# A vision tower on eight cores: the fourth scores put ahead of the next step's maxima, and the last outputs gated on another engine

## The chip, the cores and the metric

The kernel runs on all 8 cores of one Trainium2 chip. Each core takes 8 of the 64 images, works alone (no core waits for another) and has its own engines: TensorE (PE), VectorE (DVE), ScalarE (ACT), GpSimd (POOL) and SyncE (SP), which issues most transfers. The metric is the device time in microseconds (us) of the slowest core; a measurement is the median over several executions.

## The reference

Patches are projected to tokens, one attention layer is added, and then eight more attention layers ("experts") all read the same normalised tokens; their outputs are weighted by a router that keeps the two best experts of each token, and summed.

```python
h = einsum('bnf,df->bnd', patches, W) + b          # 64 images x 36 tokens x 256
h = h + attention(layernorm(h))                    # 16 heads of 16, with rotary positions
x = layernorm(h)
gates = two best of softmax(router(x)), renormalised
for e in range(8):                                 # same x for each expert
    q, k, v = x@qW[e].T + qb[e], x@kW[e].T + kb[e], x@vW[e].T + vb[e]
    o = softmax(q@k.T / 4) @ v                     # per image and head, 36 x 36
    h = h + (o@oW[e].T + ob[e]) * gates[e]
```

## The kernel before

A core holds its 288 tokens as two chunks of 128 channels. The work is nine **steps**: step 0 is the attention layer, steps 1 to 8 are the experts (`LAST` is 8). A step has four **pairs** (`p` is 0 to 3) of two images each. The order on every engine is written out by hand as a Python list of calls; semaphores alone tie the engines together, and each engine works its own list strictly in order.

For one pair, the data goes round all engines:

- `maxima(s, p)` on PE (L454): bf16 products of queries and keys, into the PSUM tile `mxb`. It waits for masked keys (`k_prep`) when a step begins, and for `mxb` to be read.
- `reduce_max(s, p)` on VectorE (L989): two instructions, one for each half (`c` is 0, 1) of `mxb`, into `rowmax`.
- `spread_max(s, p)` on GpSimd (L1298): two instructions that put minus the maxima on diagonals, into `maxdiag`.
- `subtract_maxima(s, p)` on PE (L465): two products, one for each half, that write minus the maxima into `scb`; each waits for its half of `maxdiag`, and the first for the exponentials of the pair before.
- `scores(s, p)` on PE (L477): exact products of queries and keys, added to `scb`.
- `exps(s, p)` on ScalarE (L789), `values(s, p)` on PE (L511, and the sums of the exponentials, L499), `normalize(s, p)` on VectorE (reciprocal L1002, product L1015).

Between these, PE makes the next step's queries, keys and values from weights split into a high and a low part (`project_parts`, L333); ScalarE makes the high part and GpSimd the low part (`split_w`, L1289). At the end of a step (`p` is 3) PE turns the next step's values (`turn_v`, L405), half of which ScalarE copies (L780) and half VectorE (`copy_v`, L995), into `VP`; then PE runs the output product of the step before (`project_out`, L333), whose PSUM tiles are free once those copies are done.

GpSimd's list for pair `p` of step `s` begins with `spread_max(s, p + 1)`, or with `spread_max(s + 1, 0)` at the fourth pair. Behind it stand: two `split_w` at the fourth pair (in step 4 with an `add_out` ahead of them), one `split_w` at the first, `add_out` and `split_out_w` at the second, `split_values` at the third.

An expert's output leaves PSUM through `gate_out` on VectorE (L1038: bias and gate in one instruction), and `add_out` on GpSimd adds it to `h` (L1268). For step 8 the output product is cut in three parts (`LAST_PARTS`): half the tokens, a quarter, a quarter. The first is copied by ScalarE (L915), then gated and added by GpSimd (L1341, L1344); the others are gated and added by VectorE in `finish` (L1056, L1060). Three transfers then take `h` out, each when its part is added.

## Time and profile before

| | us |
|---|---|
| three runs | 192.66, 193.24, 195.54 |
| median | 193.24 |
| the profiled execution, whole | 192.29 |
| its span on the slowest core (core 4) | 189.7 |
| spans of the eight cores | 184.5 to 189.7 |
| PE busy | 169.6 (89%) |
| VectorE busy | 134.0 (71%) |
| GpSimd busy | 115.6 (61%) |
| ScalarE busy | 114.8 (61%) |

The profile is of the slowest core of one execution; its span runs from the first to the last instruction, and 2.6 us of the profiled execution's time lie outside it. Busy is time with an instruction at work. PE's instructions overlap in the records, so its share says little of how densely it works; the waits and the start times say more. The chain of work that ended last lies on PE for 63% of the span, on VectorE for 13% and on ScalarE for 8%.

### The profile page before, as it was taken

What the parts mean: (1) busy time and instruction counts of PE and PEld (TensorE: products, weight loads), DVE (VectorE), ACT (ScalarE), POOL (GpSimd) and SP (SyncE); (2) the same over time, 40 slices, a digit from 0 to 9 for tenths busy, and PEclk for the clock granted to TensorE, in tenths of its full rate; (3) what the DMA queues carried; (4) which work ended last, traced back from release to release, by engine and by line L of the source; (5) the groups of instructions that cost most, each with busy time, mean ns of one, the idle gap of its engine ahead of it and who ended that gap; (6) DMA issues with size and microseconds to landing.
All of it is one profiled execution on the core that took longest, in us unless ns stands there. A gap on an engine that the chain in (4) does not pass through costs nothing.

```text
span 189.7 us, 8996 instructions; the slowest of 8 cores (184.5 to 189.7 us)
## 1 busy us (share of the span) xinstructions
PE 169.6 (89%) x3952; PEld 138.2 (73%) x3952; DVE 134.0 (71%) x302; ACT 114.8 (61%) x247; POOL 115.6 (61%) x141
## 2 busy tenths in 40 slices
PE   6779997888989999999998998999999699998980
PEld 6769874567778776777786886778878578876670
DVE  0003776658436687999976789979989747999791
ACT  3013764845796699966777776579677807752220
POOL 8200355820222247758699889999969917954831
PEclk9999999999999999999999999999999969999996
DMA  5839980000000230320312331222321401220002
GB/s 116 239 89 247 282 342 9 5 5 0 3 0 3 66 107 12 106 59 19 100 59 70 59 87 59 59 62 46 99 59 59 90 3 35 65 61 3 3 3 62
DMA packets 7061, 13.54 MB, mean 71 GB/s; under 512 B 1256, under 2 KB 2800, under 8 KB 7024
## 3 DMA queue, kind: packets, MB, share of 16 engines
q1 hardware_dynamic: 6592, 12.09, 22.9%
q10 hardware_dynamic: 432, 0.88, 1.9%
q8 instruction: 31, 0.51, 1.1%
q14 instruction: 6, 0.05, 0.1%
HBM read 12.67 MB, written 0.30 MB: 68 GB/s over the span
## 4 chain that ended last, share of the span: by engine, by line
PE 63%; DVE 13%; ACT 8%; DMA 5%; issue 5%; POOL 3%; ACTq 1%; DVEq 0%; POOLq 0%
PE proj L333 27%; PE scb L477 7%; PE valb L511 5%; DMA xpix<-in_pixels 5%; PE scb L465 4%; PE valb L499 4%; ACT VP L780 4%; PE proj L405 4%; PE mxb L454 3%; DVE KM L980 3%; DVE rsum L1002 3%; DVE rowmax L989 3%; PE valb L333 2%; POOL maxdiag L1298 2%; PE valb L617 1%
## 5 line engine op out<-in xcount | busy, mean ns | idle before, releaser
L1298 POOL TENSOR_TENSOR maxdiag<-rowmax,ct 128x288 bf16<-128x288 f32 x72 | 48.1, 689 | 45.7 <-DVE rowmax L989 45.2
L1002 DVE RECIPROCAL rsum<-valb 128x144 f32<-128x144 f32 x35 | 36.8, 1050 | 4.5 <-PE valb L499 4.3
L789 ACT ACTIVATE probs<-scb 128x576 f32<-128x576 f32 x36 | 23.5, 654 | 26.7 <-PE scb L477 26.6
L989 DVE TENSOR_REDUCE rowmax<-mxb 128x8 f32<-128x288 f32 x72 | 29.5, 452 | 14.3 <-PE mxb L454 14.0
L333 PE MATMUL proj<-x_hi,w_hi 128*128 128x288 f32 x84 | 27.5, 327 | 0.9 <-ACT VP L780 0.5
L1289 POOL TENSOR_TENSOR w_lo<-wx,w_hi 128x512 fp32r<-128x512 f32 x21 | 26.5, 1278 | 0.6 <-ACT w_hi L760 0.5
L477 PE MATMUL scb<-QM,kf 32*36 32x72 f32 x1152 | 24.7, 222 | 0.3 <-issue 0.3
L333 PE MATMUL proj<-x_lo,w_hi 128*128 128x288 f32 x84 | 24.8, 295 | 0.0
L333 PE MATMUL proj<-x_hi,w_lo 128*128 128x288 f32 x84 | 24.6, 293 | 0.0
L980 DVE TENSOR_SCALAR KM<-kf,ct 128x288 bf16<-128x288 f32 x32 | 19.5, 651 | 4.6 <-ACT kf L727 3.8
L780 ACT ACTIVATE VP<-proj 36x256 f32<-36x256 f32 x48 | 19.1, 398 | 4.0 <-PE proj L405 3.4
L477 PEld LDWEIGHTS scb<-QM,kf 32*36 32x36 f32 x1152 | 19.2, 108 | 1.5 <-issue 1.1
L333 PEld LDWEIGHTS proj<-x_hi,w_hi 128*128 128x128 f32 x84 | 15.7, 187 | 5.8 <-issue 3.6
L465 PE MATMUL scb<-maxdiag,same_slot 128*128 128x288 bf16 x72 | 16.5, 296 | 3.3 <-POOL maxdiag L1298 2.4
L499 PE MATMUL valb<-probs,ct 128*32 128x144 f32 x280 | 16.7, 294 | 1.7 <-issue 1.7
L511 PE MATMUL valb<-probs,VP 128*32 128x36 f32 x1152 | 16.8, 201 | 0.3 <-DVE rvar L1125 0.3
L718 ACT ACTIVATE QM<-proj,qbm,ct 128x288 f32<-128x288 f32 (+1 forms) x32 | 16.6, 575 | 0.0
L511 PEld LDWEIGHTS valb<-probs,VP 128*32 128x32 f32 x1152 | 12.8, 111 | 4.2 <-ACT probs L789 1.1
L333 PEld LDWEIGHTS proj<-x_lo,w_hi 128*128 128x128 f32 x84 | 15.8, 188 | 0.1
L333 PEld LDWEIGHTS proj<-x_hi,w_lo 128*128 128x128 f32 x84 | 15.8, 188 | 0.0
L454 PEld LDWEIGHTS mxb<-KM,QB 32*64 32x64 bf16 x576 | 7.7, 104 | 9.3 <-issue 8.5
L454 PE MATMUL mxb<-KM,QB 32*64 32x72 bf16 x576 | 11.6, 197 | 1.9 <-issue 1.9
(167 smaller groups left out, 315.0 us busy)
## 6 DMA issues: line engine op xcount, KB each, us to landing
wx<-in_wqkv SPq DMA_DIRECT2D x15, 256.0 KB, 2.7
wx<-in_wqkv SPq DMA_DIRECT2D x3, 768.0 KB, 12.3
wo<-in_wout SPq DMA_DIRECT2D x8, 256.0 KB, 2.8
gate_all<-gate_dram SPq DMA_DIRECT2D x8, 144.0 KB, 3.8
w<-in_w_attn SPq DMA_DIRECT2D x2, 512.0 KB, 7.1
xpix<-in_pixels ACTq DMA_DIRECT2D x1, 432.0 KB, 9.9
tokw<-in_tok_W SPq DMA_DIRECT2D x1, 384.0 KB, 8.2
ct<-in_table SPq DMA_DIRECT2D x1, 375.0 KB, 10.0
```

The source lines that it names most:

```text
L333: last = mm(o, lhsT, rhs, start=(k == 0), stop=(k == len(pairs) - 1))
L454: last = mm(pair_columns(mxb[slot(j), c, 0:NH * T])[:, g, i], QB[at, s % 2, g, n], KM[at, s % 2, g, :, image(n)], start=True, stop=True)
L465: mm(scb[:, c, 0:NH * T], same_slot[:], maxdiag[:, k % 2, c].rearrange("p h t -> p (h t)"), start=True, stop=False)
L477: last = mm(pair_columns(scb[positions(j), c, 0:NH * T])[:, g, i], kf[at, s % 2, g, image(n)], QM[at, s % 2, g, :, image(n)], start=False, ...
L499: last = mm(o[tile(x, g), HT:2 * HT].rearrange("p (c i t) -> p c i t", c=KC, i=2), const("ones_slot"), probs[:, k % 2].rearrange("k c (g x ...
L511: last = mm(o[tile(x, g), image(2 * c + i)], VP[:, s % 2, 2 * p + i, g * HH + 2 * c + x].rearrange("k d j -> k (d j)"), probs[:, k % 2, c, ...
L780: last = act_f(dst, src, ACT.Copy)
L980: last = v.tensor_scalar(KM[:, s % 2, chunks, x, tokens], kf[:, s % 2, chunks, tokens], xmask[:, x:x + 1], None, ALU.mult)
L989: v.tensor_reduce(rowmax[:, k % 2, c], mxb[:, c, 0:NH * T].rearrange("p (h t) -> p h t", t=T), AX, ALU.max)\
L1002: v.reciprocal(rsum[:, k % 2], (bank[2] if at_end else valb[k % 2])[:, HT:2 * HT]).then_inc(S["rsum_ready"], 1)
L1289: g_.tensor_tensor(w_lo[:, t], wx[:, (s - 1) % WQ, t], w_hi[:, t], ALU.subtract).then_inc(S["w_lo_ready"], 1)
L1298: g_.tensor_tensor(maxdiag[:, k % 2, c], rowmax[:, k % 2, c].unsqueeze(2).to_broadcast([P, NH, T]), const("negdiag").unsqueeze(1).to_broad ...
```

## The change

It has four parts.

**Fourth pair.** In steps 2 to 7 (`KEYS_LATE`; 8 is `LAST`), `maxima(s + 1, 0)` no longer stands between `subtract_maxima(s, 3)` and `scores(s, 3)`, but behind `scores(s, 3)` and both `turn_v`. On VectorE, `reduce_max(s + 1, 0)` goes from ahead of the four copies of turned values to behind them. GpSimd's list is the same there.

**Step 8, pairs.** `maxima(8, p + 1)` now goes ahead of `subtract_maxima(8, p)`.

**Last outputs.** The outputs of steps 6 and 7 are no longer gated by VectorE. ScalarE copies them with the bias (`hold_out`) into a buffer that the pixels held, and GpSimd multiplies by the gate and adds (`add_held`): four instructions in place of `add_out`'s two. For step 6 they stand behind `spread_max(8, 1)`, where `add_out(6)` stood behind `spread_max(8, 2)`. The three parts of the last output product use three PSUM banks instead of two, so the third part no longer waits for the first to be copied.

**Steps 0 and 1.** `values(0, 1)` moves up by a pair, `normalize(0, 0)` ahead of `reduce_max(0, 3)`; on ScalarE the three high parts of step 2's weights move behind the load of the Sqrt table, and step 1's first value copies all go ahead of its first exponentials.

The diff, without the semaphore's name and unchanged lines:

```diff
+        held = xpix.rearrange("p (b c) n -> p b c n", c=KC)
...
+        LAST_BANKS = (0, 1, 3)
+        KEYS_LATE = range(2, LAST)
...
-                    wait(("out_added", u + 1))
+                    wait(("out_added", u + 1), v_free(0, 1))
...
-                    last = product(proj[k % 2][:, m * n:(m + 1) * n],
+                    last = product(bank[LAST_BANKS[k]][:, m * n:(m + 1) * n],
...
-                    if (s, p) != (0, PAIRS // 2):
+                    ahead = s == LAST or (s, p) == (0, PAIRS // 2)
+                    if not ahead:
                         subtract_maxima(s, p)
                     if p + 1 < PAIRS and not late_maxima:
                         maxima(s, p + 1)
-                    elif 1 <= s < LAST and p + 1 == PAIRS:
+                    elif 1 <= s < LAST and p + 1 == PAIRS and s not in KEYS_LATE:
                         maxima(s + 1, 0)
                     if (s, p) == (1, 0):
                         replicate(1, 1)
-                    if (s, p) == (0, PAIRS // 2):
+                    if ahead:
                         subtract_maxima(s, p)
                     scores(s, p)
                     for f in early.get(p, ()):
                         f()
+                    if p + 1 == PAIRS and s in KEYS_LATE:
+                        maxima(s + 1, 0)
                     if late_maxima:
                         maxima(s, p + 1)
-                    if p:
+                    if (s, p) == (0, 1):
+                        values(0, 0)
+                        values(0, 1)
+                    elif p and (s, p) != (0, 2):
                         values(s, p - 1)
                     elif s > 1:
                         values(s - 1, PAIRS - 1)
...
-            project_last_out(2, ("half_kept", 1))
+            project_last_out(2)
...
+            def hold_out(s, g):
+
+                act.wait_ge(S["out_done"], s * UNITS + g + 1)
+                act_f(held[:, s - LAST + 2, g], proj[g][:, 0:TOK], ACT.Identity, bias=obias[:, s - 1, g:g + 1], scale=1.0)\
+                    .then_inc(S["out_read"], 1)
...
-            attend(0, {0: [lambda: keep_vt(0, 1)], 1: [lambda: copy_v(0, 1), lambda: split_w(2, 0)],
-                       2: [lambda: split_w(2, 1)], 3: [lambda: split_w(2, 2)]})
+            attend(0, {0: [lambda: keep_vt(0, 1)], 1: [lambda: copy_v(0, 1, (0,))], 2: [lambda: copy_v(0, 1, (1,))]})
             load_table(ACT.Sqrt)
+            split_w(2, 0)
+            split_w(2, 1)
             square(1, 0)
             root(1, 0)
+            split_w(2, 2)
...
-            copy_v(1, 0, (0,))
+            copy_v(1, 0)
             attend(1, {
-                0: [lambda: copy_v(1, 0, (1,)), lambda: keep_q(1, 1), lambda: keep_k(1, 1), router_bias,
+                0: [lambda: keep_q(1, 1), lambda: keep_k(1, 1), router_bias,
                     lambda: keep_q(2, 0), lambda: keep_k(2, 0)],
...
-            for s in range(2, STEPS):
+            for s in range(2, LAST):
                 if s == 3:
                     keep_first_out(0)
                 if s == 4:
                     keep_second_out(0)
                 attend(s, work_of(s))
-
-            act.wait_ge(S["out_added"], LAST * UNITS)
+            hold_out(LAST - 2, 0)
+            hold_out(LAST - 2, 1)
+            attend(LAST, {1: [lambda: hold_out(LAST - 1, 0)], 2: [lambda: hold_out(LAST - 1, 1)]})
+
             act.wait_ge(S["out_done"], LAST * UNITS + 1)
             for m in range(KC):
-                last = act_f(gated[:, m, half(0)], proj[0][:, m * HALF:(m + 1) * HALF], ACT.Identity,
+                last = act_f(held[:, 2, m, half(0)], proj[0][:, m * HALF:(m + 1) * HALF], ACT.Identity,
...
-                    dve.wait_ge(S["out_added"], LAST * UNITS)
+                    dve.wait_ge(S["out_added"], (LAST - 2) * UNITS)
                 part, n = LAST_PARTS[k], LAST_PARTS[k].stop - LAST_PARTS[k].start
                 for m in range(KC):
-                    last = v.scalar_tensor_tensor(out=gated[:, m, part], in0=proj[k % 2][:, m * n:(m + 1) * n],
+                    last = v.scalar_tensor_tensor(out=gated[:, m, part], in0=bank[LAST_BANKS[k]][:, m * n:(m + 1) * n],
                                                   scalar=obias[:, LAST - 1, m:m + 1], in1=gate_all[:, LAST - 1, part], op0=ALU.add, op1=ALU.mult)
                 last.then_inc(S["out_read"], 1)
                 dve.wait_ge(S["out_read"], (LAST - 1) * UNITS + k)
+                if k == 1:
+                    dve.wait_ge(S["out_added"], LAST * UNITS)
...
-                    elif s < LAST:
+                    elif s < LAST and s not in KEYS_LATE:
                         reduce_max(s + 1, 0)
...
-                    if p == 0 and s == LAST:
-                        gate_out(s - 2, 0)
-                        gate_out(s - 2, 1)
...
-                if s == LAST:
-                    work[2].append(lambda: gate_out(s - 1, 0))
...
                         work[p] += [lambda: copy_v(s + 1, 0), lambda: copy_v(s + 1, 1)]
+                        if s in KEYS_LATE:
+                            work[p].append(lambda: reduce_max(s + 1, 0))
                     work[p].append(lambda p=p: normalize(s, p - 1))
-                if s == LAST:
-                    work[3].append(lambda: gate_out(s - 1, 1))
...
+            normalize(0, 0)
             reduce_max(0, 3)
-            normalize(0, 0)
...
+            def add_held(s):
+                b = held[:, s - LAST + 2]
+                pool.wait_ge(gate_loaded[s - 1], 16)
+                for g in range(KC):
+                    pool.wait_ge(S["out_read"], (s - 1) * UNITS + g + 1)
+                    g_.tensor_tensor(b[:, g], b[:, g], gate_all[:, s - 1], ALU.mult).then_inc(S["held_gated"], 1)
+                    pool.wait_ge(S["held_gated"], (s - LAST + 2) * UNITS + g + 1)
+                    pool.wait_ge(S["out_added"], (s - 1) * UNITS + g + 1)
+                    g_.tensor_tensor(h[:, g], b[:, g], h[:, g], ALU.add).then_inc(S["out_added"], 1)
...
-                    if s > 3 and p == (3 if s == 4 else 1):
+                    if 3 < s < LAST and p == (3 if s == 4 else 1):
                         add_out(s - 2)
+                    if s == LAST and p == 0:
+                        add_held(s - 2)
...
-            add_out(LAST - 1)
-
-            first = gated[:, :, half(0)]
+            add_held(LAST - 1)
+
+            first = held[:, 2, :, half(0)]
```

PE at the end of step 5, a step like steps 2 to 7 (`mxb<-KM,QB` is `maxima`, `scb<-QM,kf` is `scores`, `proj<-ct,VT` is `turn_v`). Before:

```order
L465 MATMUL scb<-maxdiag,same_slot 128x288 x2
L454 MATMUL mxb<-KM,QB 64x2x36 x16
L477 MATMUL scb<-QM,kf 36x2x36 x16
L405 MATMUL proj<-ct,VT 100x128 x8
L511 MATMUL valb<-probs,VP 32x36 x16
```

and with the change:

```order
L469 MATMUL scb<-maxdiag,same_slot 128x288 x2
L481 MATMUL scb<-QM,kf 36x2x36 x16
L409 MATMUL proj<-ct,VT 100x128 x8
L458 MATMUL mxb<-KM,QB 64x2x36 x16
L515 MATMUL valb<-probs,VP 32x36 x16
```

The maxima of the next step moved past the scores and the turned values; what stands behind them is the same.

VectorE at the same place (`rowmax<-mxb` is `reduce_max` of the next step's first pair, `VP<-proj` are the copies, then comes `normalize` of the third pair). Before:

```order
L989 TENSOR_REDUCE rowmax<-mxb 128x8 x2
L995 COPY VP<-proj 36x2x128 x4
L1002 RECIPROCAL rsum<-valb 128x144
L1015 TENSOR_TENSOR OT<-valb,rsum 128x2x72
L1038 SCALAR_TENSOR_TENSOR gated<-proj,ct,gate_all 128x288
```

and with the change:

```order
L1015 COPY VP<-proj 36x2x128 x4
L1009 TENSOR_REDUCE rowmax<-mxb 128x8 x2
L1022 RECIPROCAL rsum<-valb 128x144
L1035 TENSOR_TENSOR OT<-valb,rsum 128x2x72
L1058 SCALAR_TENSOR_TENSOR gated<-proj,ct,gate_all 128x288
```

The row maxima now stand behind all four copies.

GpSimd in step 8 and the tail (`maxdiag<-rowmax,ct` is `spread_max`, two instructions for each pair; `o_lo` is the last `split_values` of step 7; the six are those of pairs 0, 1 and 2 of step 8). Before:

```order
L1283 TENSOR_TENSOR o_lo<-OT,o_hi 128x576
L1298 TENSOR_TENSOR maxdiag<-rowmax,ct 128x288 x6
L1268 TENSOR_TENSOR h<-gated,h 128x288 x2
L1298 TENSOR_TENSOR maxdiag<-rowmax,ct 128x288 x2
L1268 TENSOR_TENSOR h<-gated,h 128x288 x2
```

and with the change:

```order
L1310 TENSOR_TENSOR o_lo<-OT,o_hi 128x576
L1325 TENSOR_TENSOR maxdiag<-rowmax,ct 128x288 x4
L1299 TENSOR_TENSOR xpix<-xpix,gate_all 128x288
L1302 TENSOR_TENSOR h<-xpix,h 128x288
L1299 TENSOR_TENSOR xpix<-xpix,gate_all 128x288
L1302 TENSOR_TENSOR h<-xpix,h 128x288
L1325 TENSOR_TENSOR maxdiag<-rowmax,ct 128x288 x4
```

Four instructions on step 6's output now stand ahead of `spread_max(8, 2)`, where two stood behind it.

## Rows read from the trace of the kernel before

**Rows 1.** Waits of PE: line, releaser, total us, times, longest us.

```profile
PE scb L465 <- POOL maxdiag L1298: 2.4, 6, 0.9
PE mxb L454 <- issue: 1.9, 3, 0.7
PE valb L499 <- issue: 1.7, 1, 1.7
```

**Rows 2.** Timeline, end of step 5: start us, us, engine, line, operation, xcount [idle <-releaser].

```profile
132.87 0.32 PE L454 MATMUL mxb<-KM,QB 32*64 32x72 bf16 x16
133.03 0.67 PE L477 MATMUL scb<-QM,kf 32*36 32x72 f32 x32
133.63 1.08 PE L405 MATMUL proj<-ct,VT 128*100 128x128 f32 x8
133.92 1.30 POOL L1298 TENSOR_TENSOR maxdiag<-rowmax,ct 128x288 bf16<-128x288 f32 x2
134.31 1.78 DVE L995 COPY VP<-proj 36x256 f32<-36x256 f32 x4 [0.17 <-PE proj L405]
135.17 2.53 POOL L1289 TENSOR_TENSOR w_lo<-wx,w_hi 128x512 fp32r<-128x512 f32 x2
...
137.54 0.67 PE L477 MATMUL scb<-QM,kf 32*36 32x72 f32 x32
...
141.03 0.67 PE L477 MATMUL scb<-QM,kf 32*36 32x72 f32 x32
```

**Rows 3.** Timeline, step 8, second pair: row maxima to scores.

```profile
171.25 0.82 DVE L989 TENSOR_REDUCE rowmax<-mxb 128x8 f32<-128x288 f32 x2 [0.32 <-PE mxb L454]
171.86 1.30 POOL L1298 TENSOR_TENSOR maxdiag<-rowmax,ct 128x288 bf16<-128x288 f32 x2 [3.22 <-DVE rowmax L989]
...
173.60 0.67 PE L477 MATMUL scb<-QM,kf 32*36 32x72 f32 x32
```

**Rows 4.** Timeline of PE, end of step 3: the maxima of step 4.

```profile
101.16 0.32 PE L454 MATMUL mxb<-KM,QB 32*64 32x72 bf16 x16 [0.71 <-issue]
```

**Rows 5.** Timeline, from the end of step 4 into step 5.

```profile
118.31 0.81 DVE L989 TENSOR_REDUCE rowmax<-mxb 128x8 f32<-128x288 f32 x2
120.31 1.57 POOL L1268 TENSOR_TENSOR h<-gated,h 128x288 f32<-128x288 f32 x2
121.84 2.51 POOL L1289 TENSOR_TENSOR w_lo<-wx,w_hi 128x512 fp32r<-128x512 f32 x2
122.38 0.67 PE L477 MATMUL scb<-QM,kf 32*36 32x72 f32 x32
123.66 0.40 PE L333 MATMUL proj<-x_hi,w_hi 128*128 128x288 f32 x1
124.56 0.31 PE L333 MATMUL proj<-x_hi,w_hi 128*128 128x288 f32 x1
```

**Rows 6.** Timeline, steps 0 and 1: a weight copy, and two products of PE.

```profile
34.20 0.63 ACT L760 ACTIVATE w_hi<-wx 128x512 fp32r<-128x512 f32 x1
53.75 1.25 PE L333 MATMUL proj<-xn,wx 128*128 128x144 f32 x8 [0.58 <-ACT VP L780]
55.88 0.40 PE L333 MATMUL proj<-x_hi,w_hi 128*128 128x288 f32 x1
```

**Rows 7.** Timeline, step 8, third pair, and the tail.

```profile
176.48 0.67 PE L477 MATMUL scb<-QM,kf 32*36 32x72 f32 x32
...
184.04 1.11 PE L333 MATMUL proj<-OT,wo 128*128 128x72 f32 x8 [0.45 <-ACT gated L915]
184.13 0.79 POOL L1341 TENSOR_TENSOR gated<-gated,gate_all 128x288 f32<-128x288 f32 x1 [0.83 <-ACT gated L915]
184.16 0.92 DVE L1060 TENSOR_TENSOR h<-gated,h 128x144 f32<-128x144 f32 x1
...
185.71 0.31 DVE L1060 TENSOR_TENSOR h<-gated,h 128x144 f32<-128x144 f32 x1
```

**Rows 8.** Stretches: us; busy (x) PE, PEld, DVE, ACT, POOL; PEclk, DMA, GB/s.

```profile
150.00:156.20 6.20, 4.54 (x64) 3.50 (x56) 2.89 (x6) 1.53 (x4) 2.64 (x3) 0.72 0.15 45
```

More of the change, by code:

```diff
@@ L188, in build @@
             "r_done r_ready rmean_done rcentered rsquared rvar_done rvar_kept root_step rdiag_ready rrep_done r_normed r_relu "
-            "logit_done gstep gexp top_ready gates_step gates_ready gtr_copied gate_stored first_gated second_gated last_sums half_kept half_gated half_added out_stored").split()}
+            "logit_done gstep gexp top_ready gates_step gates_ready gtr_copied gate_stored first_gated second_gated last_sums held_gated half_kept half_gated half_added out_stored").split()}
         TOK_GROUPS = ((0, 1), (1, 3), (3, FC))
```

## The prediction

> **What bounds the kernel now.** I read the waits of PE first, then the timeline of all engines where a step ends, then step 8 and the tail. The waits [rows 1] show PE held up little: six times for GpSimd's `maxdiag`, 2.4 us in all, three times ahead of the maxima, 1.9 us, and once, 1.7 us, with no releaser. The timeline puts the six in steps 0 and 8. So in steps 2 to 7 PE sets the pace, and what VectorE and GpSimd do lies beside it. The timeline at the end of step 5 [rows 2] shows how close beside. The scores of two pairs follow each other by 141.03 - 137.54 = 3.49 us. In that time the row maxima, `maxdiag` and the low weight parts must be through, each on an engine that works its list in order. The reader is to see two things: the first `maxdiag` of the next step (133.92) starts long before PE uses it, and right behind it GpSimd starts two weight parts (135.17) that cost 2.53 us.
>
> **The change part by part.** All times are of the profiled execution, 192.29 us; the median of the three runs, 193.24, is 0.95 above it.
>
> *Fourth pair.* Call T the start of the turned values on PE. Without the maxima ahead (133.03 - 132.87 = 0.16 us) T comes 0.16 earlier [rows 2]. From T to the next step's first scores PE has 137.54 - 133.63 = 3.91 us of work, and with the maxima now in between 4.07. What VectorE and GpSimd need meanwhile: the copies start 0.68 after T (134.31 against 133.63) and take 1.78. The row maxima used to be done before them; now they start at T + 2.46. How long from there to the scores is seen in step 8, where nothing else was in the way [rows 3]: 173.60 - 171.25 = 2.35. So the scores can start at T + 4.81, and PE waits 4.81 - 4.07 = **0.74**.
>
> The delay goes on in GpSimd's list. The first `maxdiag` starts 171.86 - 171.25 = 0.61 after the row maxima [rows 3], at T + 3.07; the next instruction follows after 135.17 - 133.92 = 1.25, the two weight parts take 2.53 [rows 2], so `spread_max` of the second pair starts at T + 6.85. From its start to the scores it is 173.60 - 171.86 = 1.74 [rows 3], T + 8.59. PE, with the 0.74, would be there at T + 4.07 + 0.74 + 3.49 = T + 8.30: another **0.29**. The third and fourth pairs have no such pair of weight parts ahead. So a step's end costs 1.03. It counts for the ends of steps 2, 3, 5 and 6: **+4.1**. The end of step 7 needs no second term, as no weights are left to split, and its first falls where PE waits for `maxdiag` in step 8 anyway [rows 3]: 0, at most 0.74. Only the value copies and what they free get earlier, and nobody waits for them in these steps.
>
> What is gained is the wait ahead of step 4's maxima, which the scores no longer stand behind: **-0.7** [rows 4].
>
> *The end of step 4* is not like the others. VectorE's timeline has no gap ahead of the row maxima at 118.31 [rows 5]; that is where it now starts the copies; the row maxima follow at 118.31 + 1.78 = 120.09, the scores 2.35 later, at 122.44 against 122.38. The waits of PE in this place thus bring nothing. GpSimd starts its first `maxdiag` at 120.09 + 0.61 = 120.70, and at 121.95 `add_out`, which takes 121.84 - 120.31 = 1.53. The first weight part ends at 123.48 + 1.27 = 124.75, the second at 126.0 (2.51 for both). PE wants the first at 123.66 and the second at 124.56. It waits 1.1, then (with that) 0.35: **+1.5**.
>
> *Step 8.* GpSimd's `spread_max(8, 1)` starts at 171.86 and ends at 173.16 [rows 3]. Behind it now stand four instructions of `add_held(6)`. No row has `add_held`; the same shape, a multiplication by the gates, takes 0.79 [rows 7], so they take 3.2, and `spread_max(8, 2)` starts at 176.3. The scores follow 1.74 later, at 178.1 instead of 176.48: **+1.6**. Nothing behind it makes this good, since PE's list is in order. ScalarE's two `hold_out` lie ahead of exponentials whose scores PE has not made yet: 0.
>
> *Tail.* PE's last product waited 0.45 for ScalarE's copy [rows 7]. With a third bank it does not; it then waits for VectorE's last normalisation, which stands just before. Bounds 0 and -0.45; I take **-0.3**, as VectorE is also rid of a gate there. The last VectorE add took 0.31, while the same add beside GpSimd's multiplication took 0.92 (184.16, 184.13) [rows 7]. I count 0.31: GpSimd's last pair of instructions hangs on the first part of the output, and two parts follow on PE.
>
> On this the Trainium skill, "SBUF — State Buffer", section "SBUF: two separate sides", says that a VectorE instruction with two SBUF inputs and a GpSimd instruction take a shared port pair in turn, each for its whole length. The 0.92 agrees. By that rule the last add would take 0.6 more if GpSimd's instructions came to lie beside it.
>
> *Steps 0 and 1.* The three weight copies moved on ScalarE are 0.63 each [rows 6]; they leave the exponentials' way, and land where ScalarE waits for PE and VectorE. The product at 53.75 waited 0.58 for a value copy [rows 6]; with both copies first that goes, but two products on, at 55.88, PE takes queries that ScalarE keeps only behind the same copies and exponentials, so the wait moves there. Bounds: -0.6 if the whole wait is saved, +0.6 if one weight copy lands ahead of step 1's norm. I take **-0.1**.
>
> Sum: 4.1 - 0.7 + 1.5 + 1.6 - 0.3 - 0.1 = 6.1, and 192.29 + 6.1 = **198.4**.
>
> **The rivals.**
>
> *Only the first wait stays.* If GpSimd catches up on the weight parts (its list has gaps, as it waits for row maxima), the 0.29 and the 1.5 go: 6.1 - 4 x 0.29 - 1.5 = 3.4, **195.7**. For it: both are differences of long sums, and PE's first wait gives GpSimd time. Against it: I counted that time already. 17%.
>
> *The clock falls in step 8.* The one long wait of PE, 1.7 [rows 1], stood before a stretch at a mean granted clock of 0.72 of 2.4 GHz over 6.2 us [rows 8]; at 1.2 GHz for part of it, that is 3.5 us at half speed. The wait in step 8 has about the same length (1.6). If it ends the same way, PE loses up to half of 3.5 us: **200.1**. Against: there the engine had stood quite still, here it waits in two pieces. 13%.
>
> *The chain fits after all: not slower.* The place is the stretch from T to the next scores. The price of 0.74 hangs on the copies' 1.78 lying between turned values and row maxima. Should the chain be shorter than PE's 4.07 us, by copies that overlap with the maxima's start or a faster start of GpSimd, all four 1.03 and the 1.5 go, and with them only gains stay: -0.7, the 0.7 ahead of step 5's maxima (the longest of the three [rows 1]), -0.1, with +1.6 and -0.3 at the end: 192.1. It decides at 0.74 less than I read. Every engine's order speaks against it. 10%.
>
> *The shared port.* With the last add beside GpSimd, 198.4 + 0.6 = 199.0. 5%.
>
> *As summed.* 55%. That the change does less than it says is excluded by the order of each engine; it does more than its words, as the table names steps 2 to 7.
>
> **How the numbers follow.** The predicted time is the likeliest, 198.4. The range is 194.6 to 200.6: down to the first rival with the bounds of the small terms (-0.6 and -0.45), up to the clock case with the +0.6. It leaves out the case that fits and a little at either end. 2% of 193.24 is 3.9 us, about what a measurement of this kernel can tell from no change. Slower by more than 2% means over 197.1: nearly all of the sum as stated, the clock and the port, a small part of the first rival, 0.69. Faster by over 2% (under 189.4) would need the fitting chain and cheap GpSimd work in step 8: 0.05. Within 2%: 0.26.
>
> **What would show it.** In the profile after, PE should wait for `maxdiag` at the first and second pair of steps 3 to 7 (about 0.7 and 0.3), and over 1 us for `w_lo` at the start of step 5; the waits for PE's maxima should shrink from 1.9 to that of step 1; PE should wait more than 1 us in step 8 for `maxdiag`, while GpSimd works on `xpix`; the last product should not wait for ScalarE. The prediction is wrong if the step ends show no new wait of PE, or if GpSimd's four instructions in step 8 end before PE's third pair.

## The result: slower by 2.4%, and the profile after

The changed kernel takes **197.6 us** in the median of five runs (196.43 to 197.88) against 192.9 (192.41 to 195.54), a ratio of 1.024 with a 95% interval of 1.020 to 1.028: clear of no change, with its lower end at the 2% line. The forecast was 198.4. The profiled execution of the change took 197.6 us, 5.3 more than that of before: its slowest core, 7, has a span of 195.5 against 189.7 (+5.8), and what lies around the span fell from 2.6 to 2.1.

From the page after: the span, the busy time by engine, the granted clock of PE in 40 slices, and the chain of waits by engine.

```profile
span 195.5 us, 9003 instructions; the slowest of 8 cores (191.4 to 195.5 us)
PE 174.1 (89%) x3952; PEld 140.9 (72%) x3952; DVE 133.0 (68%) x298; ACT 116.7 (60%) x251; POOL 118.5 (61%) x145
...
PEclk9999996999999999999999999999999999999998
...
PE 51%; DVE 19%; POOL 9%; ACT 8%; issue 5%; DMA 5%; ACTq 0%; POOLq 0%; DVEq 0%
```

PE does the same work, but holds 51% of the chain where it held 63; VectorE has 19 in place of 13 and GpSimd 9 in place of 3. The one dip of the clock while PE works lies in step 0, none in step 8. The waits of PE on core 7 (line, releaser, total us, times, longest) answer to [rows 1]:

```profile
PE scb L469 <- POOL maxdiag L1325: 4.5, 11, 0.9
PE mxb L458 <- issue: 1.6, 2, 1.1
PE proj L337 <- POOL w_lo L1316: 1.3, 2, 1.1
PE valb L616 <- POOL gates L1272: 1.1, 1, 1.1
```

Eleven waits for `maxdiag` where there were six, two for `w_lo` and a long one for the router's gates. The end of step 5 as the timeline of core 7 shows it (start us, us, engine, line, operation; it answers to [rows 2]):

```profile
140.62 1.08 PE L409 MATMUL proj<-ct,VT 128*100 128x128 f32 x8
141.31 1.77 DVE L1015 COPY VP<-proj 36x256 f32<-36x256 f32 x4 [0.89 <-PE proj L409]
141.63 0.32 PE L458 MATMUL mxb<-KM,QB 32*64 32x72 bf16 x16
143.11 0.82 DVE L1009 TENSOR_REDUCE rowmax<-mxb 128x8 f32<-128x288 f32 x2
143.71 1.29 POOL L1325 TENSOR_TENSOR maxdiag<-rowmax,ct 128x288 bf16<-128x288 f32 x2 [2.70 <-DVE rowmax L1009]
143.99 0.43 PE L337 MATMUL proj<-o_hi,wo_lo 128*128 128x288 f32 x2
144.52 0.28 PE L469 MATMUL scb<-maxdiag,same_slot 128*128 128x288 bf16 x1
144.96 2.52 POOL L1316 TENSOR_TENSOR w_lo<-wx,w_hi 128x512 fp32r<-128x512 f32 x2
145.06 0.30 PE L469 MATMUL scb<-maxdiag,same_slot 128*128 128x288 bf16 x1 [0.26 <-POOL maxdiag L1325]
145.44 0.67 PE L481 MATMUL scb<-QM,kf 32*36 32x72 f32 x32
...
147.43 1.30 POOL L1325 TENSOR_TENSOR maxdiag<-rowmax,ct 128x288 bf16<-128x288 f32 x2
```

With T = 140.62 the row maxima start at T + 2.49, `maxdiag` at T + 3.09, the scores at T + 4.82, the second pair's `spread_max` at T + 6.81; the forecast had 2.46, 3.07, 4.81 and 6.85. The maxima are on PE at 141.63, and VectorE comes to them 1.2 us after they end, since it copies. PE's wait is more than the 0.26 in the brackets: it lies ahead of both products on `maxdiag`. The first starts 0.53 after the start of the output products ahead of it, the second 0.54 after the first, where it was 0.27 and 0.13 before the change.

For the rest I read one number per pair of blocks: the time from the start of the previous pair's scores to that of this pair's, as a median over the eight cores. (The 4.20 for (0, 2) in the expectations of r5 and r11 leaves out one core, on which PE stops inside a pair's scores; over all eight it is 4.32.) It tells terms of 0.1 us apart, where the whole time moves by 1 us from run to run. (5, 1) is the second pair of step 5; "last add" is the time from the last scores to the end of VectorE's last add, "end" from there to the end of the span.

```
                before  after    r1     r2     r3     r4     r5     r9
(0,2)             3.18   4.32   4.07   4.03   4.44   4.06   3.18   4.16
(0,3)             2.29   2.02   2.02   2.02   2.02   2.02   2.30   2.02
(2,3)             4.56   4.47   4.63   4.47   4.47   4.47   4.48   4.34
(3,0)             4.52   5.79   4.52   6.18   5.79   5.79   5.79   5.79
(3,1)             3.57   3.86   3.57   3.70   3.49   3.86   3.86   3.86
(3,2)             4.41   4.90   4.41   4.41   4.25   4.90   4.90   4.90
(3,3)             4.48   3.60   4.47   3.55   3.55   3.55   3.67   3.66
(4,0)             4.54   5.46   4.54   6.20   5.46   5.46   5.46   5.33
(4,1)             3.48   3.80   3.48   3.48   3.75   3.73   3.81   3.97
(4,3)             4.51   3.57   4.51   3.67   3.57   3.57   3.57   3.56
(5,0)             5.06   6.19   5.06   6.17   6.19   6.19   6.19   5.65
(5,1)             3.67   5.24   3.67   3.51   3.67   5.24   5.23   5.23
(5,3)             3.49   3.33   3.49   3.33   3.33   3.33   3.33   3.33
(6,0)             4.52   5.45   4.52   6.17   5.45   5.45   5.46   4.93
(6,1)             3.48   3.73   3.48   3.48   3.49   3.73   3.73   3.73
(7,0)             5.07   5.46   5.10   6.18   5.46   5.45   5.46   4.93
(8,0)             4.52   5.30   4.71   6.36   5.30   5.30   5.30   4.98
(8,1)             2.63   2.04   2.02   2.02   2.03   2.03   2.04   2.05
(8,2)             2.88   4.50   4.51   4.51   4.51   3.11   4.50   4.48
last add          6.91   6.45   6.45   6.45   6.45   6.45   6.46   6.45
end               3.65   2.49   2.49   2.49   2.49   2.49   2.50   2.49
```

### The profile page after: what moved, and what is told of

Read it like the earlier page. It is cut to its first block, busy times and chain, and to the rows that moved or that the text cites. A ratio compares the mean times of both kernels' runs of the same rounds, so it can differ in the third digit from the quotient of the medians.

```text
span 195.5 us, 9003 instructions; the slowest of 8 cores (191.4 to 195.5 us)
## 1 busy us (share of the span) xinstructions
PE 174.1 (89%) x3952; PEld 140.9 (72%) x3952; DVE 133.0 (68%) x298; ACT 116.7 (60%) x251; POOL 118.5 (61%) x145
## 4 chain that ended last, share of the span: by engine, by line
PE 51%; DVE 19%; POOL 9%; ACT 8%; issue 5%; DMA 5%; ACTq 0%; POOLq 0%; DVEq 0%
PE proj L337 20%; PE scb L481 7%; DMA xpix<-in_pixels 5%; PE valb L515 5%; POOL maxdiag L1325 4%; DVE VP L1015 4%; PE scb L469 4%; DVE rowmax L1009 3%; PE valb L503 3%; ACT VP L790 3%; DVE rsum L1022 3%; PE mxb L458 2%; PE proj L409 2%; DVE KM L1000 2%; PE mxb L337 2%
## 5 line engine op out<-in xcount | busy, mean ns | idle before, releaser
L337 PE MATMUL proj<-x_hi,w_hi 128*128 128x288 f32 x84 | 27.7, 330 | 2.7 <-POOL w_lo L1316 1.3
L469 PE MATMUL scb<-maxdiag,same_slot 128*128 128x288 bf16 x72 | 17.7, 293 | 5.8 <-POOL maxdiag L1325 4.5
L515 PE MATMUL valb<-probs,VP 128*32 128x36 f32 x1152 | 17.5, 204 | 0.7 <-issue 0.5
L503 PE MATMUL valb<-probs,ct 128*32 128x144 f32 x280 | 16.7, 299 | 0.0
L515 PEld LDWEIGHTS valb<-probs,VP 128*32 128x32 f32 x1152 | 13.4, 114 | 3.4 <-DVE rvar L1142 0.3
L726 ACT ACTIVATE QB<-proj,ct 128x288 bf16<-128x288 f32 (+1 forms) x16 | 7.8, 487 | 12.4 <-PE proj L337 12.3
L469 PEld LDWEIGHTS scb<-maxdiag,same_slot 128*128 128x128 bf16 x72 | 5.8, 97 | 12.5 <-POOL maxdiag L1325 5.6
```

The source lines that it names most:

```text
L337: last = mm(o, lhsT, rhs, start=(k == 0), stop=(k == len(pairs) - 1))
L469: mm(scb[:, c, 0:NH * T], same_slot[:], maxdiag[:, k % 2, c].rearrange("p h t -> p (h t)"), start=True, stop=False)
L503: last = mm(o[tile(x, g), HT:2 * HT].rearrange("p (c i t) -> p c i t", c=KC, i=2), const("ones_slot"), probs[:, k % 2].rearrange("k c (g x ...
L515: last = mm(o[tile(x, g), image(2 * c + i)], VP[:, s % 2, 2 * p + i, g * HH + 2 * c + x].rearrange("k d j -> k (d j)"), probs[:, k % 2, c, ...
```

## The experiments

Each kernel is the changed one with one edit; ratios are to the kernel before, run on the same chip. The change itself stands at 1.024.

**r1: the fourth pair put back.**

```
-        KEYS_LATE = range(2, LAST)
+        KEYS_LATE = ()
```

> The changed kernel with the fourth pair of steps 2 to 6 as it was (maxima of the next step ahead of the scores, their row maxima ahead of the value copies); steps 0, 1 and 8 stay changed. Theory: the waits at the ends of these steps are the largest part of the loss. By the forecast's terms 4 x 1.03 + 1.5 - 0.7 = 4.9 us come back: 197.6 - 4.9 = 192.7, and PE waits for maxdiag only in steps 0 and 8. Rival: the ends of the steps are refunded by the shorter waits ahead of the maxima, and the loss sits in step 8 and in steps 0 and 1: 195.5 to 197.

191.55 us, ratio **0.9945** (0.990 to 0.999), 2.9% under the change. From (3, 0) to (7, 0) all times are back at those of before, within 0.03 us, (3, 2) too. The theory stands: the fourth pair is the loss, 5.7 us by the two ratios, where the theory had 4.9. What stays in r1 is a small gain.

**r2: the row maxima ahead of the copies on VectorE, PE's order kept.**

```
+                        if s in KEYS_LATE:
+                            work[p].append(lambda: reduce_max(s + 1, 0))
                         work[p] += [lambda: copy_v(s + 1, 0), lambda: copy_v(s + 1, 1)]
-                        if s in KEYS_LATE:
-                            work[p].append(lambda: reduce_max(s + 1, 0))
```

> The changed kernel with the order of PE kept, but on VectorE the row maxima of the next step ahead of the value copies. Theory of the forecast: the copies' 1.78 us ahead of the row maxima make PE's wait for maxdiag, and nobody waits for the copies; then 4 x 1.03 + 1.5 = 5.6 us go: about 192. Rival: VectorE has to do both between the turned values and the work behind them, so the wait only moves to the products that need the bank that the copies empty. In the trace of the change PE already waits 0.3 us for the copies at the end of step 4; row maxima that start 1.4 us after the turned values and take 0.82 put the copies some 1.5 us later, so PE would wait about 1.1 us at each of six step ends in place of 0.9 + 0.3: 197 to 198.5, with PE waiting for VP and not for maxdiag.

198.14 us, ratio 1.030 (1.023 to 1.037). The rival was right. Waits of PE, slowest core, and then the end of step 5 on core 2:

```profile
PE proj L337 <- DVE VP L1015: 6.1, 5, 1.3
PE scb L469 <- POOL maxdiag L1325: 2.7, 5, 0.9
```

```profile
137.55 0.82 DVE L1009 TENSOR_REDUCE rowmax<-mxb 128x8 f32<-128x288 f32 x2 [1.67 <-PE mxb L458]
138.41 1.77 DVE L1015 COPY VP<-proj 36x256 f32<-36x256 f32 x4
139.33 0.53 PE L337 MATMUL proj<-o_hi,wo_hi 128*128 128x288 f32 x2 [1.22 <-DVE VP L1015]
```

VectorE stands idle 1.67 for the maxima, PE then 1.22 for the copies. Late maxima leave VectorE two jobs for one place, and either order stops PE; with the copies first (6, 0) grows by 0.9, with the maxima first by 1.7 (to 6.17). The change's order of these two is the better one of a bad pair.

**r3: short weight parts.**

```
+                n = 32 if s > 3 and t < 2 else D
-                g_.tensor_tensor(w_lo[:, t], wx[:, (s - 1) % WQ, t], w_hi[:, t], ALU.subtract)
+                g_.tensor_tensor(w_lo[:, t, :, 0:n], wx[:, (s - 1) % WQ, t, :, 0:n], w_hi[:, t, :, 0:n], ALU.subtract)
```

> The changed kernel with GpSimd's two low weight parts at the ends of steps 2 to 6 cut to 32 of 256 columns (the other columns keep older values): their 2.5 us become about 0.6. Theory: the second pair's wait (0.25 to 0.32 us at four step ends) and the wait of over 1 us for w_lo at the start of step 5 go, the first pair's wait of 0.9 stays: 197.6 - 4 x 0.3 - 1.5 = about 195. Rival: GpSimd has time enough and the second pair waits because of VectorE: only the 1.3 us for w_lo go, 196.2. Second rival: the first pair's wait hangs on GpSimd too: under 194.

193.79 us, ratio 1.012 (1.007 to 1.018): 2.3 us less by the ratios, where the theory had 2.7. (3, 1) and (6, 1) go from 3.86 and 3.73 to 3.49 and (5, 1) from 5.24 to 3.67, about the times of before, while (6, 0) stays at 5.45. So the 0.29 and the 1.5 come from the weight parts, and the first wait does not. (4, 1) falls less than the theory says, from 3.80 to 3.75 in the median: three cores are at 3.49, and on the others PE stops for about 0.2 us ahead of that pair's maxima, with no releaser (0.19 on core 1). (3, 2) falls too, from 4.90 to 4.25; what the router has to do with the weight parts is told further below.

**r4: `add_held(6)` in halves.**

```
-                    if s == LAST and p == 0:
-                        add_held(s - 2)
+                    if s == LAST and p in (0, 1):
+                        add_held(s - 2, (p,))
```

> The changed kernel with add_held(6) in two halves on GpSimd, one behind spread_max(8, 1) and one behind spread_max(8, 2), in place of all four instructions behind spread_max(8, 1). Theory: each half is 1.6 us and fits between two pairs, so the wait of PE for maxdiag at the third pair of step 8 (0.93 + 0.26) goes: 197.6 - 1.6 = 196.0. Rival: the wait moves to the fourth pair, whose spread_max stands behind the second half: 197.2 to 197.6.

197.34 us, ratio 1.027 (1.020 to 1.034): the whole time shows nothing. The trace does; GpSimd on core 0 in step 8:

```profile
180.04 0.79 POOL L1299 TENSOR_TENSOR xpix<-xpix,gate_all 128x288 f32<-128x288 f32 x1
180.91 0.81 POOL L1302 TENSOR_TENSOR h<-xpix,h 128x288 f32<-128x288 f32 x1
181.67 1.30 POOL L1325 TENSOR_TENSOR maxdiag<-rowmax,ct 128x288 bf16<-128x288 f32 x2
182.92 0.80 POOL L1299 TENSOR_TENSOR xpix<-xpix,gate_all 128x288 f32<-128x288 f32 x1
```

Each half fits between two `spread_max`, (8, 2) falls from 4.50 to 3.11, and (8, 3) stays at 2.73. The median span over the cores is 191.7 against 194.1. But the slowest core sets the time, and here it took 195.1, 3.4 over the median (1.4 after the change): what the cores scatter is more than the edit.

**r5 and r6: steps 0 and 1 put back**, in r5 wholly, in r6 only this part:

```
-                    if (s, p) == (0, 1):
-                        values(0, 0)
-                        values(0, 1)
-                    elif p and (s, p) != (0, 2):
+                    if p:
                         values(s, p - 1)
...
-            normalize(0, 0)
             reduce_max(0, 3)
+            normalize(0, 0)
```

> The changed kernel with all that it moves in steps 0 and 1 put back (values of the first pairs, first normalisation, the three weight copies and the value copies on ScalarE). The times between the scores of two pairs, as a median over the cores, tell more here than the whole. Before and after the change they are 3.18 and 4.20 us up to the third pair of step 0, 2.29 and 2.02 up to its fourth, 15.36 and 15.59 up to step 1, 6.63 and 6.51 in step 1, 4.17 and 3.78 up to the third pair of step 2. Theory: all five belong to this part of the change and fall back to the first numbers, 0.3 to 0.5 us in sum, with the first the largest. Forecast: -0.1 for the part, so no difference beyond 0.1. Rival: the first is a lower clock that some cores had in that stretch, and stays at about 4.

> As the run before, but only the values and the first normalisation are put back; ScalarE keeps the changed order. Theory: the 1.0 us up to the third pair of step 0 goes (the values of the second pair, 0.7 us of products, stand no longer ahead of the maxima that VectorE and GpSimd need for that pair), 3.2 to 3.5; the gains in step 1 and at the third pair of step 2 belong to ScalarE and stay (6.51 and 3.78). Rival: the third pair of step 0 stays at about 4, since the value copy on ScalarE is late.

One execution each, 196.56 and 199.05 us, too few for a verdict on the whole. In r5, (0, 2) is 3.18 and (0, 3) 2.30 again, so both belong to the change; (2, 2) stays at 3.78 and does not: before it was 3.78 on four cores and 4.6 to 5.1 on the others. r6 has 3.48, 1.87, then 15.91 and 6.50; the four sum to 27.8, between 27.5 before and 28.4 after. Its 3.48 lies in the range of the theory (3.2 to 3.5), but between two groups: four cores at 3.18, four at 3.8 to 4.1; and the sum changes at (0, 3) and (1, 0) too, which the theory had not. What the 1.1 us at (0, 2) is, the cores tell. The windows around it, core 7 and then core 3 of the change (stretch, us, busy by engine, granted clock, DMA):

```profile
30.40:34.90 4.50, 4.50 (x151) 3.56 (x150) 2.31 (x5) 1.11 (x3) 1.30 (x2) 0.66 0.01 4
30.40:34.90 4.50, 4.06 (x183) 2.89 (x182) 3.40 (x7) 1.81 (x4) 2.00 (x4) 1.00 0.01 4
```

Core 7 has a mean clock of 0.66 there, so for two thirds of it the 1.2 GHz level, and needs 4.43 us; core 3 has 2.4 GHz throughout and needs 3.34, hardly more than the 3.18 of before. Both had waited 0.90 and 0.32 for the same two `maxdiag` just ahead. On a third kind of core the clock is full and PE stops inside the second pair's values with no releaser (core 2):

```profile
32.33 0.19 PE L515 MATMUL valb<-probs,VP 128*32 128x36 f32 x1 [0.62 <-issue]
```

Over the profiled runs but r6, (0, 2) is over 0.1 above its best in 57 of 72 cores with the new order, in 11 of 32 with the old. The two causes part cleanly. The 1.2 GHz level lies in the interval on 21 of the 72 cores and on 15 of the 40 that have the old order of the values (with r6), so it doesn't come from the edit. A stop as on core 2, of 0.29 to 1.17 us, is there on the other 36 of the 72 and on none of the 40. So the edit costs 0.16 at full clock, and on half of the cores a stop; what PE waits for in a stop is told in the last section. In r12, which has the old order, five cores have the low level, and its median at (0, 2) is 4.02.

**r7: the last product in the first one's bank.**

```
-        LAST_BANKS = (0, 1, 3)
+        LAST_BANKS = (0, 1, 0)
-            project_last_out(2)
+            project_last_out(2, ("half_kept", 1))
```

> The changed kernel with the last product in the bank of the first again, behind ScalarE's copy of the first output part. Forecast: the third bank is what gains in the tail, so 0.3 us come back between the last scores and VectorE's last add (6.45 to about 6.75; 6.9 before the change). Rival from the trace of the change: ScalarE's copy ends 1.2 us before VectorE's normalisation lets the last product start, so the bank changes nothing: 6.45, and the end of the span 2.5 later.

196.28 us in one execution; last add 6.52 in place of 6.45, end 2.47. The rival was right: the third bank is worth 0.06.

**r8: step 7's output gated by VectorE.**

```
+                    if s == LAST and p == 2:
+                        work[p].append(lambda: gate_out(s - 1, 0))
                     work[p].append(lambda p=p: normalize(s, p - 1))
+                    if s == LAST and p == 3:
+                        work[p].append(lambda: gate_out(s - 1, 1))
...
-            add_held(LAST - 1)
+            add_out(LAST - 1)
```

> The changed kernel with step 7's output gated by VectorE again, into the buffer that the last part uses too, as before the change, in place of ScalarE's hold_out(7) and GpSimd's add_held(7). The first output part keeps its new buffer, and ScalarE does not wait for GpSimd. From the last scores to the end of the span it was 10.6 us before and 8.9 after. Theory: half of the gain is the gate that is off VectorE's list, half the buffer that ScalarE need not wait for: VectorE's last add at about 6.9 in place of 6.45, GpSimd's last add at about 5.7 (5.1 after, 6.6 before), the end at 9.4 to 9.6. Rival: it is all the gate, 10.5. Second rival: all the buffer, 8.9.

198.73 us in one execution. Last add 6.66, end 2.97: 9.63 in all, between 8.93 and 10.56. The theory stands for the whole and for GpSimd's last add (5.75); VectorE's came earlier than the 6.9 it had. So 0.7 of the 1.6 is the way that step 7's output takes: the gate that VectorE is rid of, and the adds that GpSimd is done with sooner. The 0.9 that this kernel keeps I put down to the new buffer, since r7 leaves the bank 0.06; no run took the buffer back by itself. The tail on core 0:

```profile
189.82 0.79 POOL L1377 TENSOR_TENSOR h<-xpix,h 128x288 f32<-128x288 f32 x1
189.86 0.92 DVE L1082 TENSOR_TENSOR h<-gated,h 128x144 f32<-128x144 f32 x1
190.64 1.97 SPq L257 DMA_DIRECT2D out_h<-h  x3
191.22 0.31 DVE L1082 TENSOR_TENSOR h<-gated,h 128x144 f32<-128x144 f32 x1
```

GpSimd's add ends at 190.61, and only then does SyncE start the three stores, in its own order, 1.97 us for the three.

**r9: VectorE's copies at half size.**

```
+                    n = dst.shape[-1] // 2 if s > 3 else dst.shape[-1]
-                    last = v.tensor_copy(dst, src)
+                    last = v.tensor_copy(dst[..., 0:n], src[..., 0:n])
```

> The changed kernel with VectorE's value copies at the ends of steps 3 to 7 at half their columns (the other half of these values is older): their 1.78 us become about 1.1. Theory of the forecast: PE's wait for the first maxdiag (0.9) is the copies' time on VectorE less the room that PE's work leaves, so it shrinks by what the copies lose, 0.6 to 0.8: the time up to the first pair of steps 4 and 6 falls from 5.46 to 4.6 to 4.9 (4.5 before the change, with the maxima ahead), and that to the second pair from 3.8 to at most 3.8. Rival: the wait is the way PE to VectorE to GpSimd and back, whatever VectorE has before it: 5.4 stays.

```profile
139.72 1.24 DVE L1016 COPY VP<-proj 36x128 f32<-36x128 f32 x4 [0.89 <-PE proj L409]
140.99 0.82 DVE L1009 TENSOR_REDUCE rowmax<-mxb 128x8 f32<-128x288 f32 x2
```

196.84 us in one execution. The copies lost 0.54 (1.24 on core 0 against 1.78), less than I had thought; (6, 0) and (7, 0) lost 0.53, from 5.46 to 4.93. There the first wait follows the copies one to one, which excludes the rival. The forecast for step 4 missed: (4, 0) fell to 4.93 on one core alone and to 5.33 in the median, and (4, 1) rose to 3.97, as PE stops there with no releaser (on core 1 for 0.47 us inside the values ahead of (4, 0), and for 1.70 ahead of the maxima before (4, 1)).

**r10 to r12: what is best.** r10 is r1 with r4's edit; r11 has steps 0 and 1 put back too; r12 is r11 with `KEYS_LATE = (6,)`.

> The first run's kernel (fourth pair of steps 2 to 6 as it was) with add_held(6) in two halves as in the fourth run. Steps 0 and 1 stay changed. By the times between scores the first run has the 1.6 us of step 8 still to lose, of which the split gave back 1.4: 0.9945 less 0.007 = 0.987 of the kernel before, 190.5. Rival: the split showed nothing in the whole time of the fourth run (1.027 against 1.024), and shows nothing here: 0.9945.

> As the run before, with steps 0 and 1 put back too. Theory: with the values of two pairs in a row, most cores run the stretch up to step 0's third pair at a lower granted clock (3.34 us at full clock, 4.2 in the median, 3.18 before the change), so another 0.8 us go: 0.983, 189.7. Rival: the slowest core sets the time and loses its clock elsewhere: no difference to the run before.

> As the run before, with the fourth pair changed at the end of step 6 alone. In the kernel before and in the first run, half of the cores needed 1.1 to 3.5 us more than 4.52 up to the first pair of step 7, with a wait of PE that has no releaser in front; with the change nearly all need 5.45 there. Theory: PE's wait for maxdiag (0.9) takes the place of that wait, so the median core loses 0.4 to 0.9, but the slowest gains 1 to 2: 0.975 to 0.983. Rival: the wait without a releaser comes back at another step, and the 0.9 is paid on top: 0.985 to 0.99.

r10: 192.08 us, ratio 0.9925 (0.986 to 0.999). r11: **190.43 us, 0.989 (0.984 to 0.995)**. r12: 191.05 us, 0.992 (0.987 to 0.997). r11 is faster than the kernel before, by 1.1%, and by 3.4% than the change; (8, 2) is 3.09 in all three. The intervals of r1, r10 and r11 overlap, so of the steps between them only the trace speaks: r10's interval holds both its forecasts, and r11's holds its rival's "no difference" but not the 0.983. r11's reason was wrong as well: the low clock comes with either order. r12's gain did not come: (7, 0) is 5.45 to 6.14 there, and the rival stands closer (0.985 to 0.99) than the theory.

## Why the prediction came out, and where its steps missed

**The end of a step: right.** Row by row T + 2.46, 3.07, 4.81 and 6.85 became 2.49, 3.09, 4.82 and 6.81. The first wait adds 0.94 to (6, 0), with 0.16 saved at the fourth pair: 0.78 against the 0.74. r9 shows that the copies make it, one to one. The second adds 0.25 against 0.29, and r3 shows that the weight parts make it, at the ends of steps 2, 5 and 6 in full. The end of step 3 costs 0.36 ((3, 3), (4, 0) and (4, 1) together) where 1.03 - 0.7 = 0.33 was said.

**The end of step 4: right**, and for the reason given. The waits for the weight parts, forecast as 1.1 and 0.35, are 1.09 and 0.22 in the timeline of core 7:

```profile
128.97 2.52 POOL L1316 TENSOR_TENSOR w_lo<-wx,w_hi 128x512 fp32r<-128x512 f32 x2
130.39 0.37 PE L337 MATMUL proj<-x_hi,w_hi 128*128 128x288 f32 x1 [1.09 <-POOL w_lo L1316]
131.63 0.37 PE L337 MATMUL proj<-x_hi,w_hi 128*128 128x288 f32 x1 [0.22 <-POOL w_lo L1316]
```

(4, 3), (5, 0) and (5, 1) sum to +1.75; the term was 1.5.

**"It counts for the ends of steps 2, 3, 5 and 6": too little for 2, not to be seen in the median at 6, and 7 was not nothing.** At the end of step 2 it is +1.47, and another 0.49 at (3, 2), where PE waits 1.1 for the gates in place of r1's 0.6. I had not looked at what this step has of its own. The lines are from core 7, the last one from core 4 of before:

```profile
89.36 0.82 DVE L1009 TENSOR_REDUCE rowmax<-mxb 128x8 f32<-128x288 f32 x2
90.30 1.29 POOL L1325 TENSOR_TENSOR maxdiag<-rowmax,ct 128x288 bf16<-128x288 f32 x2 [4.70 <-DVE rowmax L1009]
91.55 2.50 POOL L1316 TENSOR_TENSOR w_lo<-wx,w_hi 128x512 fp32r<-128x512 f32 x2
91.61 1.25 DVE L1175 TENSOR_TENSOR lg<-lg,rs 72x32 f32<-72x32 f32 x1
```

```profile
88.95 0.43 DVE L1158 TENSOR_TENSOR lg<-lg,rs 72x32 f32<-72x32 f32 x1
```

GpSimd starts its first `maxdiag` here 0.94 after the row maxima, on every core, before the change too, and not 0.61 as in step 8, where I had taken it: that is the 0.33 by which (3, 0) grows more than (6, 0). And the router's subtraction on VectorE now comes to lie beside a whole weight part: it takes 1.25 us on every core, ending as the first part ends, in place of 0.43 before and of 0.30 in r3, whose parts are short. All that the router has behind it, the gates last, comes later by that. I had looked for two engines in each other's way in the tail alone. At the end of step 6 the median rose by 0.47 only, as before half of the cores lost 1.1 to 3.5 us up to (7, 0) with the wait that has no releaser ([rows 1], [rows 8]); at best cores it is 4.52 to 5.46, as said. At the end of step 7 I had put 0, with 0.74 as the bound; against r1 it is 0.45.

**Step 8: the term right, but not alone.** Core 7:

```profile
179.00 0.79 POOL L1299 TENSOR_TENSOR xpix<-xpix,gate_all 128x288 f32<-128x288 f32 x1
...
181.50 0.79 POOL L1302 TENSOR_TENSOR h<-xpix,h 128x288 f32<-128x288 f32 x1
182.25 2.54 POOL L1325 TENSOR_TENSOR maxdiag<-rowmax,ct 128x288 bf16<-128x288 f32 x4
183.06 0.28 PE L469 MATMUL scb<-maxdiag,same_slot 128*128 128x288 bf16 x1 [0.93 <-POOL maxdiag L1325]
```

The four instructions at 0.79 stand where they were said to, and (8, 2) is +1.62. But the new order of PE in step 8, maxima ahead of the subtraction, gains 0.6 at (8, 1) and gives 0.2 back at (8, 0) (r1 shows both without the fourth pair). Before, VectorE stood idle 0.32 for these maxima [rows 3]; now it takes them at once. I had not costed this order, and step 8 as a whole is +1.2, not +1.6.

**Tail: the step that failed most.** It gained 1.6 (0.46 to the last add, 1.17 behind it), not 0.3, and the third bank that I named first is worth 0.06 (r7); the gate that I named beside it counts for more (r8). What I had not seen is the rest. Before, ScalarE's copy of the first part shared a buffer with step 7's gated output, and waited for VectorE's gate and GpSimd's add; GpSimd's last add ended at 185.79, and SyncE's three stores went out behind it in order, the third at 187.17, 1.1 us after VectorE's last add had ended. Now, on core 7:

```profile
189.15 0.65 ACT L935 ACTIVATE xpix<-proj,ct 128x144 f32<-128x144 f32 x2 [1.18 <-PE proj L337]
190.82 0.79 POOL L1373 TENSOR_TENSOR h<-xpix,h 128x288 f32<-128x288 f32 x1
191.02 1.11 PE L337 MATMUL mxb<-OT,wo 128*128 128x72 f32 x8 [0.18 <-DVE OT L1035]
191.64 1.94 SPq L257 DMA_DIRECT2D out_h<-h  x3
192.69 0.31 DVE L1082 TENSOR_TENSOR h<-gated,h 128x144 f32<-128x144 f32 x1
```

GpSimd is done 1.4 us before VectorE, and the third store starts as VectorE ends. I had followed PE and VectorE and left out SyncE's queue, which was the last to finish. How much the new buffer gives is argued from r7 and r8 (0.9), not shown by itself. The add counted at 0.31 was right. On the port: the Trainium skill, "SBUF — State Buffer", section "SBUF: two separate sides", has VectorE and GpSimd take the shared pair in turn. The traces agree: in r8 the add beside GpSimd's took 0.92 and ended only 0.17 after it, alone it took 0.31.

**Steps 0 and 1: -0.1 said, +1.0 in the median** ((0, 2) to (1, 1): 1.14 - 0.27 + 0.22 - 0.12). What ScalarE's value copies do came as said: PE's wait of 0.58 for them is gone, two products on PE waits 0.45 for the queries, and (1, 1) gains 0.12. But the values and the normalisation that move in step 0 got no term, and no reason for none. At full clock and with no stop (0, 2) grows by 0.16 in place of 1.14, and the four sum to about 0; the rest of the 1.0 is the stops, which come with the new order alone, and the clock. My rival put a falling clock into step 8, behind its long wait; there it is at 1.00 on all cores. It falls in step 0, on four cores of eight here, and no less often with the old order.

**The sum.** By the medians of the cores the terms are 6.0 for the fourth pair with the gates, 1.2 for step 8, 1.0 for steps 0 and 1, less 0.4 at (2, 2), which moves without the edit, and -1.6 for the tail: 6.2, next to the forecast's 6.1, but out of misses of +1.1, -0.4, +1.1, -0.4 and -1.3 that cancel. That the number came so close is luck; that the step ends are the largest part of the loss is not. The time of the slowest core rose less, by 5.3 in the profiled executions and by 4.7 in the medians of the runs. From core 4 of before to core 7 of after the spans differ by 5.8, and 0.5 less lies around them. The span of the median core rose by 7.2, of which 0.65 lie ahead of the first scores, a time that scatters from 27.0 to 27.7 whatever the kernel. The ends of the range were not added up right: -0.1 and -0.3 were in the sum already when their bounds were taken off or put on in full. Taken once, they are about 195.0 and 200.8, and 197.6 lies inside either way.

## What to carry to other kernels

To move work of one engine later, so that it no longer waits, is paid for where the next engine in the chain has a second job: draw the whole way, here PE, VectorE, GpSimd and back, from a common T, with each list in order; at the end of step 5 it came out to 0.05 us. Draw it anew for each step that has work of its own, as the router's here, and for the last instruction of the program, through the queue that stores the output; there the third bank gave 0.06, the way of step 7's output and, as far as argued, the new buffer the rest of 1.6. And compare the intervals between like events, core by core, when the whole time moves by less than it scatters.

## What the runs showed that I had not expected

The waits of PE with no releaser come at the same instruction on several cores, and the traces tell what most of them are. Up to (7, 0) PE stopped 0.83 to 1.66 us at the first of the sums (L499, in the variants L503) on four cores of eight in the kernel before, on four in r1 (0.77 to 1.64), and on one after the change (1.21). On core 4 of before the clock fell behind it (0.72, [rows 8]), on core 0, with 1.03 us, it did not. On core 4 of before the stop and the clock made (7, 0) 7.99 in place of 4.52.

The profile has a DMA queue for instructions, here from the page after (packets, MB, share of the 16 engines):

```profile
q8 instruction: 31, 0.51, 1.0%
```

Its packets are of 16 KB and come 3.3 to 10.7 us apart, 5.0 in the median. With 31 they go with PE, as no other engine has nearly as many instructions. The fourteen profiled runs have 173 stops of PE of over 0.25 us with no releaser, not counting those ahead of maxima. Every one of the 173 ends 1.2 to 1.7 us after such a packet has landed; of all starts of PE's instructions, 10% lie at that distance, and the stops ahead of maxima spread from 1.0 to 6.4. The stop of 0.62 on core 2 at (0, 2) ends at 32.33, the packet landed at 31.04; the stop of 1.66 on core 4 of before ends at 152.00, the packet landed at 150.69. So in these stops PE waits for its own instructions. The Trainium skill, "Runtime: NRT & Kernel Launch", section "Instruction fetch mechanics", has each engine fetch its instructions in blocks, at a cost that is mostly hidden. The blocks agree; the cost is not hidden here, up to 2.0 us at one instruction. Why the stops come with the new order of the values in step 0 and not with the old, no run shows.
